# Linear attention: denominators on column tiles, scaling on GpSimd, fp32 output product, and an earlier key product

## What was changed

The denominators were made with the queries as weights, tokens on partitions; now the key sums (32 columns) are the weights and the four token tiles of a chunk go to four column tiles of 32. Reciprocals are spread over the 128 feature rows by four fp32 matmuls with mask matrices, which are made at the start, in place of a ScalarE expansion and four transposes. The first chunk's queries are scaled by VectorE as before, the other three by GpSimd, from a copy that ScalarE makes of the spread reciprocals. The output product is a plain fp32 product with no split of queries or kvw. The next batch's first key product is issued right after kvw, into psT. Cut to its core:

```diff
+            def q_scale(b, c):
+                pool.wait_ge(s_rw, b * (NC - 1) + c)
+                pool.wait_ge(s_qf, b * NC + c + 1)
...
+                pool.tensor_tensor(qs[c % 2][:], qf[:, :, toks(c)],
+                                   rwide[c % 2].unsqueeze(1).to_broadcast([P, 2, CH]), ALU.mult).then_inc(s_qs, 1)
...
-            def q_low(b, c):
...
                     if b + 1 < B and c == NC - 1:
                         norm(0, b + 1, 1)
+                        h_low(b + 1, 0)
                     q_rope(b, c)
...
-                q_low(b, 1)
-                q_low(b, 2)
+                q_scale(b, 1)
+                q_scale(b, 2)
                 norm(1, b, 0)
-                if b + 1 < B:
-                    h_low(b + 1, 0)
-                else:
+                q_scale(b, 3)
+                if b == B - 1:
                     w2_low(0, 0)
-                q_low(b, 3)
...
-                    if b >= 1 and c < 2:
-                        act_e.wait_ge(s_o, (b - 1) * NC + (1, NC)[c])
...
-            def rden_expand(b, c):
...
-            def q_high(b, c):
...
+            def rden_wide(b, c):
...
+                act_e.activation(rwide[c % 2], psK[:, 1, :], ACT.Copy).then_inc(s_rw, 1)
...
+            def spread_masks(): 
...
+                for r in range(TPC):
+                    rows = slice(r * TILE, (r + 1) * TILE)
+                    last = act_e.activation(spread[rows, r, :], psK[rows, 0, 0:P], ACT.Copy)
...
                 key_sums(b)
                 if b + 1 < B:
-                    normalise_first(b + 1, 1)
+                    modulate(0, b + 1, 0)
...
-                dve.tensor_scalar(den[:], den_ps(c), EPS_DEN, None, ALU.max).then_inc(s_dch, 1)
+                dve.tensor_scalar(rden[c % 2], den_ps(c), EPS_DEN, None, ALU.max).then_inc(s_dch, 1)
...
-                dve.reciprocal(rden[:], den[:]).then_inc(s_rden, 1)
+                dve.reciprocal(rden[c % 2], rden[c % 2]).then_inc(s_rden, 1)
...
-                dve.tensor_tensor(hlo[0][:], hfull[0][:], hhi[0][:].bitcast(F32), ALU.subtract).then_inc(s_qlo, 1)
...
-                dve.tensor_tensor(kvw_lo[:].rearrange("p f n -> p (f n)"), psQ[:, 1, :],
...
+                if (n, c) == (1, 0) and b + 1 < B:
+                    pe.wait_ge(s_km, (b + 1) * KP + 1)
...
+                for f in range(2):
+                    for r in range(TPC):
+                        mm = pe.matmul(den_ps(c)[r * TILE:(r + 1) * TILE, :], ks_bd[:, f, :],
+                                       qf[:, f, c * CH + r * P:c * CH + (r + 1) * P], start=(f == 0), stop=(f == 1))
...
+            def rden_spread(b, c):
...
                 for r in range(TPC):
-                    for f in range(2):
-                        mm = pe.matmul(den_ps(c)[:, r * HEADS:(r + 1) * HEADS],
...
+                    mm = pe.matmul(psK[:, 1, r * P:(r + 1) * P], spread[:, r, :], rden[c % 2], start=True, stop=True)
...
+            def spread_masks():
...
                 for r in range(TPC):
-                    mm = split_product((psG, psQ)[c % 2][:, r // 2, (r % 2) * D:(r % 2 + 1) * D],
...
+                    for f in range(2):
+                        mm = pe.matmul((psG, psQ)[c % 2][:, r // 2, (r % 2) * D:(r % 2 + 1) * D],
+                                       qs[c % 2][:, f, r * P:(r + 1) * P], kvw[:, f, :], start=(f == 0), stop=(f == 1))
...
                 mm.then_inc(s_kvw, 1)
+                if b + 1 < B:
+                    k_product(b + 1, 0)
                 den_product(b, 2)
-                rden_turn(b, 1)
+                rden_spread(b, 1)
...
                 out_product(b, 2)
                 if b + 1 < B:
-                    k_product(b + 1, 0)
                     turn(0, b + 1, 1)
                     out_product(b, 3)
```

More of the change, by code:

```diff
@@ L36 @@
 HALF = HD // 2
+TILE = 32
 E, FF = 8, 1024
@@ L56 @@
 S_KEYS = (0, 1, 0, 1)
-S_OUT = (0, 1, 2, 1)
 K_PARTS = [[slice(0, TPC)]] * (NC - 1) + [[slice(0, TPC // 2), slice(TPC // 2, TPC)]]
@@ L106, in build @@
             kf = [sb(f"kf{p}", [P, TPC, D], at=keys) for p in range(2)]
-        hhi_x = sb("hhi_x", [P, KD, CH], F32R, at=att)
-        hlo_x = sb("hlo_x", [P, KD, CH], F32R, at=att)
+        qs = [sb(f"qs{p}", [P, 2, CH], at=att) for p in range(2)]
         wqk_hi = sb("wqk_hi", [P, KD, 2 * D], F32R, at=att)
@@ L117, in build @@
         mkv = sb("mkv", [P, P // 2], at=att)
-        mh = sb("mh", [P, HEADS], at=att)
+        mh = sb("mh", [P, TILE], at=att)
+        spread = sb("spread", [P, TPC, P], at=att)
         ks = sb("ks", [P, 2], at=att)
-        ks_bd = sb("ks_bd", [P, 2, HEADS], at=att)
-        den = sb("den", [P, TPC * HEADS], at=att)
-        rden = sb("rden", [P, TPC * HEADS], at=att)
+        ks_bd = sb("ks_bd", [P, 2, TILE], at=att)
         ct = sb("ct", [P, B, KD], at=att)
@@ L127, in build @@
         sT = sb("sT", [P, B, KD], at=att)
-        kvw_hi = sb("kvw_hi", [P, 2, D], F32R, at=att)
-        kvw_lo = sb("kvw_lo", [P, 2, D], F32R, at=att)
+        kvw = sb("kvw", [P, 2, D], at=att)
         rowmod = sb("rowmod", [P, B, 2, D], at=att)
         xhat = [sb(f"xhat{p}", [P, TPC, D + 1], at=att) for p in range(NC)]
-        hfull = [sb(f"hfull{p}", [P, KD, CH], at=att) for p in range(2)] + [uq]
-        hhi = [sb(f"hhi{p}", [P, KD, CH], F32R, at=att) for p in range(2)] + [hhi_x]
-        hlo = [sb(f"hlo{p}", [P, KD, CH], F32R, at=att) for p in range(2)] + [hlo_x]
+        hfull = [sb(f"hfull{p}", [P, KD, CH], at=att) for p in range(2)]
+        hhi = [sb(f"hhi{p}", [P, KD, CH], F32R, at=att) for p in range(2)]
+        hlo = [sb(f"hlo{p}", [P, KD, CH], F32R, at=att) for p in range(2)]
         stats = sb("stats", [P, NLN, TPC, 6], at=att)
@@ L150, in build @@
         gsgn, gmag = (qf[:, j, T - 2 * D:] for j in range(2))
-        rx = [tk_flat[:, p * 512:(p + 1) * 512].rearrange("p (t h j) -> p t h j", t=TPC, j=HALF) for p in range(2)]
+        rden = [uk_flat[:, 768 + p * P:768 + (p + 1) * P] for p in range(2)]
+        rwide = [tk_flat[:, p * 512:(p + 1) * 512] for p in range(2)]
         sTb = qf[:, 0, T // 2:T // 2 + KD * P].rearrange("p (k n) -> p k n", k=KD)
@@ L226, in build @@
         s_kvw = sem("kvw_in_psum")
-        s_kwhi = sem("kvw_hi_ready")
-        s_kwlo = sem("kvw_lo_ready")
+        s_kvwe = sem("kvw_ready")
         s_den = sem("den_in_psum")
@@ L231, in build @@
         s_rden = sem("rden_ready")
-        s_rx = sem("rden_expanded")
-        s_R = sem("rdenT_in_psum")
+        s_R = sem("rden_spread_in_psum")
+        s_rw = sem("rden_spread_ready")
+        s_mask = sem("spread_masks")
         s_qs = sem("q_scaled")
-        s_qhi = sem("q_scaled_hi")
-        s_qlo = sem("q_scaled_lo")
         s_o = sem("attn_out_in_psum")
@@ L288, in den_ps, with k_ps @@
         def den_ps(c):
-            return (psG if c == 1 else psK)[:, 0, 0:TPC * HEADS]
+            return (psG if c == 1 else psK)[:, 0, 0:P]
+        def k_ps(b, c):
+            return psT if b >= 1 and c == 0 else psK
         def tiles(c):
@@ L309, in _ @@
             load(ident[:], eye, CEYE)
+            sp.wait_ge(s_ini, 1)
+            load(mh[:, 0:HEADS], mask_h, CMH)
             sp.dma_start(xres[:, 0, tiles(1), :], xv[0, :, tiles(1), :]).then_inc(s_x[1], 16)
@@ L319, in _ @@
             load(rq[:, 3, :, :], ropeq[:, 3, :, :], CRQ3)
-            load(mh[:], mask_h, CMH)
             load(wv_sb[:], rows(wv), CWV)
@@ L358, in _ @@
                 pool.memset(xhat[p][:, :, D:D + 1], 1.0).then_inc(s_pini, 1)
-            pool.wait_ge(s_pini, 3 + NC)
+            pool.memset(spread[:], 0.0).then_inc(s_pini, 1)
+            pool.wait_ge(s_pini, 4 + NC)
             def norm(n, b, c):
@@ L393, in q_rope @@
                 pool.tensor_tensor(tq[:, 1, :], tq[:, 1, :], uq[:, 0, :], ALU.add).then_inc(s_qo, 1)
+            def q_scale(b, c):
+                pool.wait_ge(s_rw, b * (NC - 1) + c)
+                pool.wait_ge(s_qf, b * NC + c + 1)
+                pool.wait_ge(s_qs, b * NC + c)
+                if b * NC + c >= 2:
+                    pool.wait_ge(s_o, b * NC + c - 1)
+                pool.tensor_tensor(qs[c % 2][:], qf[:, :, toks(c)],
+                                   rwide[c % 2].unsqueeze(1).to_broadcast([P, 2, CH]), ALU.mult).then_inc(s_qs, 1)
             def k_rope(b, c):
@@ L399, in k_rope @@
                     pool.tensor_tensor(tk[:, r, 1, :], tk[:, r, 1, :], uk[:, r, 0, :], ALU.add).then_inc(s_ko, 1)
-            def q_low(b, c):
-                pool.wait_ge(s_qhi, b * NC + c + 1)
-                j = S_OUT[c]
-                pool.tensor_tensor(hlo[j][:], hfull[j][:], hhi[j][:].bitcast(F32), ALU.subtract).then_inc(s_qlo, 1)
             def w1_low(b, f):
@@ L571, in k_exp @@
                     act_e.activation(tk[:, r, :, :], tk[:, r, :, :], ACT.Relu).then_inc(s_ke, 1)
-            def rden_expand(b, c):
[L575 to L579, removed]
-            def q_high(b, c):
[L582 to L585, removed]
+            def rden_wide(b, c):
```

(131 more changed lines are left out.)

## What the kernel has to compute

```python
q_feat = jax.nn.elu(q * SCALE) + 1.0
k_feat = jax.nn.elu(k) + 1.0
kv = jnp.einsum('bhtd,bhtv->bhdv', k_feat, v)
k_sum = k_feat.sum(axis=2)
denom = jnp.maximum(jnp.einsum('bhtd,bhd->bht', q_feat, k_sum), 1e-06)
out = jnp.einsum('bhtd,bhdv->bhtv', q_feat, kv) / denom[..., None]
out = out.transpose(0, 2, 1, 3).reshape(B, T, D)
return out @ W_out
...
h = _layernorm(x, axis=-1) * (1 + ca) + sa
x = x + ga * _L0_attn_ref(h, L0_attn_W_qkv, L0_attn_W_out)
h = _layernorm(x, axis=-1) * (1 + cb) + sb
x = x + gb * _L0_ffn_ref(h, L0_ffn_Wr, L0_ffn_br, L0_ffn_W1, L0_ffn_b1, L0_ffn_W2, L0_ffn_b2)
```

## Where the time went without the edit

| what | value |
|---|---|
| median of 3 runs | 359.11 us (358.07 to 361.62) |
| the profiled execution's own time | 360.05 us |
| its span in the trace | 358.0 us |
| TensorE matmul busy | 337.3 us, 94% |
| VectorE busy | 255.7 us, 71% |
| GpSimd busy | 175.0 us, 49% |
| ScalarE busy | 168.6 us, 47% |
| granted TensorE clock, mean | 0.986 |

### One profiled run, no edit

The page is one execution under the profiler, slowest core; times in us unless marked ns, Lnnn a source line. Parts: engine busy times, 40 slices in busy tenths (PEclk is TensorE's granted clock), DMA queues, the critical chain, the costliest instruction groups (busy, mean ns, idle before and its releaser), DMA issues.

```text
span 358.0 us, 5603 instructions
## 1 busy us (share of the span) xinstructions
PE 337.3 (94%) x2134; PEld 297.4 (83%) x2134; DVE 255.7 (71%) x419; ACT 168.6 (47%) x286; POOL 175.0 (49%) x179
## 2 busy tenths in 40 slices
PE   8799996999888989899989999999999999999996
PEld 4659795988877777799879989999999999999996
DVE  4476799679785667798999974746978696374442
ACT  1369745566488984266378522223542222222220
POOL 1547798246989585198999600003991650000000
PEclk9699999989999999999999999999999999999999
DMA  8990100000000006000000018100101001010011
GB/s 269 384 327 12 49 2 2 0 2 2 0 1 2 0 2 234 16 2 0 3 0 2 0 30 280 60 0 2 60 2 60 0 2 59 2 59 2 0 60 59
DMA packets 14619, 18.30 MB, mean 51 GB/s; under 512 B 1538, under 2 KB 12674, under 8 KB 14594
## 3 DMA queue, kind: packets, MB, share of 16 engines
q1 hardware_dynamic: 13794, 16.90, 14.0%
q10 hardware_dynamic: 800, 1.05, 0.9%
HBM read 13.76 MB, written 4.19 MB: 50 GB/s over the span
## 4 chain that ended last, share of the span: by engine, by line
PE 56%; DVE 14%; ACT 13%; POOL 7%; issue 6%; DMA 3%; SPq 1%; ACTq 0%; DVEq 0%
PE psT L1025 21%; PE psQ L1025 14%; PE psK L1025 10%; DMA rawcat<-wmod 3%; ACT hhi L540 3%; ACT hfull L540 2%; DVE a L866 2%; PE psG L1146 2%; POOL hlo L387 2%; DVE stats L722 2%; PE psK L1161 2%; ACT h2T L544 1%; PE psK L1100 1%; PE psT L1057 1%; ACT uk L570 1%
## 5 line engine op out<-in xcount | busy, mean ns | idle before, releaser
L617 ACT ACTIVATE act<-psT,b1c 128x512 f32<-128x512 f32 x64 | 43.9, 686 | 112.2 <-PE psT L1025 81.5
L866 DVE CAST a_late<-act 128x512 fp32r<-128x512 f32 x32 | 16.9, 528 | 31.9 <-ACT act L617 31.9
L410 POOL TENSOR_TENSOR w1split<-rawcat,w1split 128x256 fp32r<-128x256 f32 x16 | 16.1, 1010 | 46.6 <-ACT w1split L601 46.6
L1025 PE MATMUL psT<-h2hi_even,w1split 128*128 128x512 f32 x128 | 35.4, 398 | 1.5 <-DVE h2lo_even L854 1.5
L866 DVE CAST a<-act 128x512 fp32r<-128x512 f32 x32 | 22.6, 705 | 18.0 <-ACT act L617 17.9
L1025 PE MATMUL psT<-h2hi_odd,w1split 128*128 128x512 f32 x128 | 35.2, 397 | 0.0
L868 DVE TENSOR_TENSOR a<-act,a 128x512 fp32r<-128x512 f32 x32 | 34.2, 1068 | 1.1
L1146 PE MATMUL psG<-xhat,kf 128*128 128x257 f32 x128 | 29.6, 383 | 4.4 <-DVE kf L774 3.4
L1146 PEld LDWEIGHTS psG<-xhat,kf 128*128 128x128 f32 x128 | 23.8, 189 | 9.8 <-DVE kf L774 5.2
L868 DVE TENSOR_TENSOR a_late<-act,a_late 128x512 fp32r<-128x512 f32 x32 | 28.6, 893 | 1.1
L1025 PEld LDWEIGHTS psT<-h2hi_even,w1split 128*128 128x128 f32 x128 | 21.9, 190 | 4.8 <-DVE h2lo_even L854 1.9
(11 more groups left out here) (178 smaller groups left out, 899.6 us busy)
## 6 DMA issues: line engine op xcount, KB each, us to landing
rawcat<-w SPq DMA_DIRECT2D x4, 1024.0 KB, 6.0
xres<-x SPq DMA_DIRECT2D x7, 512.0 KB, 8.5
out<-xres SPq DMA_DIRECT2D x7, 512.0 KB, 2.9
rq<-ropeq SPq DMA_DIRECT2D x4, 512.0 KB, 10.3
rawcat<-wmod SPq DMA_DIRECT2D x1, 1024.0 KB, 9.1
xres<-x ACTq DMA_DIRECT2D x1, 512.0 KB, 3.5
rawcat<-wmod SPq DMA_DIRECT2D x1, 512.0 KB, 5.5
tq<-wqk ACTq DMA_DIRECT2D x1, 512.0 KB, 6.8
```

Source lines behind the costliest of these rows:

```text
L410: pool.tensor_tensor(w1split[:, f, 1, :, :], w1raw[:, :, at], w1split[:, f, 0, :, :].bitcast(F32), ALU.subtract).then_inc(s_w1, 1)
L617: act_e.activation(act[t % 2][:], psT[:, t % 2, :], ACT.Relu, bias=b1c[:, b, f:f + 1]).then_inc(s_act, 1)
L866: dve.tensor_copy(ahi[t % RING], act[t % 2][:]).then_inc(s_ahi, 1)
L1025: mm = pe.matmul(ps, lhs[k][a], rhs[k][r], start=first and j == 0, stop=last and j == len(passes) - 1, skip_group_check=shared)
```

## Timing with the edit

Run time stayed within half a per cent, down by 0.43%.

The changed kernel took 357.31 us (median of 20 runs, 356.70 to 359.89) against 359.24 us (20 runs, 357.73 to 361.62): a ratio of 0.9957, 95% interval 0.9937 to 0.9977, so about 1.5 us less. The two averages, 357.7 and 359.1, lie 1.4 us apart; the two medians lie 1.9 apart, as that of before falls into the upper of two groups of times.

What follows compares the result with a forecast made beforehand. TensorE was taken to bound the kernel, also in the middle stages. Terms +2.4 +0.5 -1.5 -1.0 -1 -1 summed to -1.6 us, giving 357.5 us, range 353.0 to 361.5.

Steps and rivals of the forecast that it cites:

- TensorE's own work: Each chunk: fp32 output product +0.85 us, spreading reciprocals +0.54, denominators -1.1; net +1.2 a batch, +2.4 in all.
- Making the mask matrices at the start: At the kernel's start: making the masks for spreading reciprocals adds about 0.5 us.
- Clock: Batch 0's first output product: 4.33 us instead of 2.86 at lower clock; key product ahead removes that loss, -1.5 us.
- Key product's wait: Next batch's first key product, in batch 0's middle stage: its own wait for GpSimd goes, -1.0 us.
- Second chunk: Next batch's second chunk: modulation no longer waits for the last output product, but its turn needs a residual; -1 us.
- Batch 1: VectorE loses three scalings and two subtractions, reaching hidden-layer splits earlier, -1 us; GpSimd's scalings queue behind weight work.
- The strongest way to the other side: Column tiles do not overlap, output products wait for GpSimd's scaling: TensorE work +11 us, half hidden in waits; 364 us.

## Looking back

### Why the prediction came out near, though several of its steps missed

The forecast was 357.5 us, a sum of -1.6; measured were 357.31 us and about -1.5. The total held; most of its terms did not, and that their errors cancelled was luck: TensorE's own work came out 3.4 us better than forecast, while the move of the key product cost 1.8 us where it was to save 1.0.

**What moved the time.** The main cause of the gain is the new layout of the denominators: with the key sums as weights in four column tiles a chunk's denominators take about 0.6 us of TensorE instead of 1.9, eight times. With that layout alone undone in the changed kernel the time was 366.0 us, 8.7 more (6.1 between the two traced executions, neither of which lost clock after the first 24 us). Most of the saving is spent again: on the spreading of the reciprocals, on the fp32 output products, on new waits and on the early place of the key product.

Where the difference lies shows in three parts, two of them read from traces and one from the times of executions. Batch 0's middle stage is counted from its first denominators to the next batch's first query product. From there to the end the kernel before takes 259.1 to 259.2 us in three traces and the changed one 257.9: -1.3 us. That needs the light denominators and the fp32 output product with relieved VectorE and ScalarE together: with only the denominators and their spreading changed the stretch stays at 259.2, and with everything but the new layout of the denominators it grows to 262.2. What the fp32 product and GpSimd's scaling each add was not tried apart. In the middle stage itself, against a trace of the kernel before without lowered clock there, the change costs 0.6 us (32.25 against 31.7), because the early key product costs 1.8: put back to its old place, the stage took 30.5 and the kernel 355.1 us. Third, a loss of TensorE clock became rarer: the 20 timed executions before average 359.1 us and those after 357.7; taken without those of lower clock (told by their times before: 9 from 357.7 to 358.3, average 358.0; after: 16, average 357.2) the gain is 0.8. So by this sorting some 0.6 of the 1.4 us comes from the clock. That is an estimate: two later executions of the kernel before had 0.985 and took only 358.2 and 358.5.

**TensorE's own work, forecast +2.4.** The denominators were to save less than the spreading and the plain fp32 output product cost. This term had the wrong sign: matmul time fell, from 337.3 us in the first trace of before, or 335.6 in a trace at a mean clock of 0.990, to 334.6. The denominators were taken at 0.8 us in four column tiles and measured 0.57 to 0.65 against 1.9, so eight of them save about 10 us. The spreading was right (0.99 forecast, 0.89 to 1.09 measured). The fp32 output product was taken at 0.85 more than the split one, from the time of another product with 257 columns; it takes about 3.5 against 2.9 to 3.1, so +0.4 to +0.6.

**Making the mask matrices at the start, forecast +0.5.** Not seen: the first denominators start at 64.8 to 65.9 us in the three traces of before and at 64.9 to 65.9 in the five with masks, averages 65.4 and 65.5. In a spread of 1.1 us half a microsecond is not ruled out.

**Clock, forecast -1.5.** In the first trace of before the first output product took 4.33 us at a granted clock of 0.68, and the key product, issued ahead of it, was to keep the clock up. The size was near (4.33 us against 3.10 at full clock, 1.2), the cause was not. With only the denominators and their spreading changed, and no key product ahead, none of ten executions fell below a mean clock of 0.988; with the key product alone put back late, all four had 0.990; with the key product early but the denominators in the old layout, four of five had 0.986. So the loss is frequent with the heavy denominators and rare with the light ones, wherever the key product stands; the layout of the denominators accounts for it, as far as these counts go. In the two traces with the loss, TensorE had come out of denominators with 16 streamed columns a pass, small products and transposes; a third trace of the same program had the same work there and no loss. What exactly brings it on in one execution and not in the next stays open, as does where it strikes in the 4 of 20 executions of the changed kernel. The forecast also took one trace for every execution: the loss is in more than half of them.

**Key product's wait, forecast -1.0.** This step failed. At its old place, after the third output product, the key product waited 1.0 us for GpSimd's subtraction. That wait did go, but the product was then gone from the place where it bridged VectorE's third residual, and TensorE waited 2.26 us there. Letting the residual go one set of statistics earlier cut that wait to 1.41 us and the stage by as much.

**Second chunk, forecast -1.** The next batch's second chunk was no longer to wait for the last output product, only for a residual. ScalarE's modulation of it did start earlier, at 94.27 us, ahead of the end of the last output product (before, at 97.63, right behind it). But the turn waits for the residual, as was said, and the next batch's first stage, from its first query product to the first hidden tile, shrank only from 46.1 to 45.7 us. With the key product put back late it is 45.7 us too, so its early place has no part in this.

**Batch 1, forecast -1, as VectorE comes to the hidden layer's splits earlier.** The size was about right: from the first hidden tile to the first projection 25.8 us against 26.25, and after that 186.3 against 186.8, together -0.9. The cause holds in part. VectorE ends the first split of a hidden tile 21.2 us after the first hidden tile starts, against 26.2, where it ended just as the projection began; and with only the denominators changed, which leaves VectorE its scalings, this stretch did not shrink at all. What TensorE has less to do counts too: its busy time there fell from 26.1 to 24.9 us, and waits of 0.6 us for GpSimd's scaling and 0.3 for VectorE's reciprocals took most of that back. After the projection a wait of 1.1 us for ScalarE's normalisation is gone, which the forecast did not name.

**The strongest way to the other side** was 364 us, had the column tiles not overlapped. Turning the denominators round with all else kept took 366.0 us: the size was near, and the condition did not come about.

### What to carry to other kernels

Where an engine takes its work in program order, as TensorE's products run in these traces, moving a product forward is worth the idle time at its new place less the idle time that it leaves uncovered at the old one; look at both, not only at the wait that it had. Where a trace shows a lowered clock, look at the mean clock of many executions before giving the loss to an edit: it may be there in only part of them. And light TensorE work is worth its size only where the engines that feed it keep up: some 10 us less for denominators, about 4 of it spent on spreading the reciprocals, brought a ratio of 0.9959 when nothing else was changed.

### What the runs showed that was not expected

The same program, unchanged, gave mean granted clocks of 0.990, 0.986 and 0.981 in different executions, with about 2 us between the first two in one set of executions and 0.1 to 0.3 us between 0.990 and 0.985 in another. The second stretch at low clock lay within 74 to 79 us in one trace and within 66 to 74 in another. And the whole change timed hardly better than one of its parts: a ratio of 0.9957 against 0.9959 with only the denominators and their spreading changed, averages of 357.7 and 357.9 us. The early key product alone took 1.8 us of what the rest brought.
